# Decoder layer on one core: the softmax operands of the first head group spread ahead of the others, and the first two expert chunks' high products ahead of the low part of x2

### What is the reference?

```python
x = layernorm(x + attn(x))      # per token, head: 8x8 states by a decaying scan, a solve, a gate
x = layernorm(x + xattn(x, ctx))  # 16 heads of 8, 154 context rows, softmax
x = layernorm(x + ffn(x))

def ffn(x):                     # 16 experts, 4 chosen per token, hidden 512, model 128
    dist2 = sum((x[:, :, None, :] - keys) ** 2, -1)
    logits = -dist2 + einsum('bld,ed->ble', x, rw) + rb
    topv, topi = top_k(logits, 4); w = softmax(topv)
    hidden = gelu(einsum('bld,efd->blef', x, w1) + b1)
    exp_out = einsum('blef,edf->bled', hidden, w2) + b2
    return sum(w[..., None] * take(exp_out, topi), axis=2)
```

### Which lines change?

The cast that spreads `mh` into `QS` is cut in two, slice 0 first, and both count up `qm_ready`; the first score product waits for the first count, the sixth for the second. `mh` moves from `Pt`, whose first slice the first exponential overwrites, to `Osb`. After the transposes of x2 of batch 0 one warming product is left out; the first two chunks' products with the high part of x2 are issued as soon as `x2H` and the weights are there, their products with `x2L` after that, then the logits, then chunks 2 and 3 as before.

```diff
-        mh = Pt[:, 0, :].bitcast(F32R)
...
         Osb = sb("Osb", [P, NQ, S])
+        mh = Osb[:, 0, :].bitcast(F32R)
...
             def scores(b, i):
                 qd, st = divmod(i, 5)
                 ahead = 3 - b
-                if i < ahead:
-                    pe.wait_ge(s["qm_ready"], b + 1)
-                else:
+                if i == 0:
+                    pe.wait_ge(s["qm_ready"], 2 * b + 1)
+                elif i == 5:
+                    pe.wait_ge(s["qm_ready"], 2 * b + 2)
+                if i >= ahead:
                     pe.wait_ge(s["p_ready"], 20 * b + i - ahead + 1)
...
             x2_transposes(0)
-            keep_warm(0, 1)
-            logits(0)
             pe.wait_ge(s["rep_used"], 2 * NR)
             pe.wait_ge(s["m_ready"], 2 * NM)
-            for c in range(FC):
+            pe.wait_ge(s["ws_ready"], 1)
+            pe.wait_ge(s["x2H_ready"], 1)
+            for c in range(2):
+                mm(PS[:, h_bank(0, c), :], w1H[:, 0, c * P:(c + 1) * P], x2H[:, 0, :], start=True, stop=False)
+                mm(PS[:, h_bank(0, c), :], w1L[:, 0, c * P:(c + 1) * P], x2H[:, 0, :], start=False, stop=False)
+            pe.wait_ge(s["x2L_ready"], 1)
+            for c in range(2):
+                inc(mm(PS[:, h_bank(0, c), :], w1H[:, 0, c * P:(c + 1) * P], x2L[:, 0, :], start=False, stop=True), "h_ready")
+            logits(0)
+            for c in range(2, FC):
                 up_chunk(0, 0, c)
...
-                step(V.tensor_copy(QS[96:P, :, :], bc(f(mh[96:P, :]), 1, NQ)), "qm_ready")
+                emit(V.tensor_copy(QS[96:P, 0, :], f(mh[96:P, :])), "qm_ready")
+                step(V.tensor_copy(QS[96:P, 1:, :], bc(f(mh[96:P, :]), 1, NQ - 1)), "qm_ready")
```

### What does the profiler show before the change?

The page is one execution under the profiler, slowest core; times in us unless marked ns, Lnnn a source line. Parts: engine busy times, 40 slices in busy tenths (PEclk is TensorE's granted clock), DMA queues, the critical chain, the costliest instruction groups (busy, mean ns, idle before and its releaser), DMA issues. The chain is left out here.

```text
span 410.8 us, 6038 instructions
## 1 busy us (share of the span) xinstructions
PE 351.3 (85%) x1992; PEld 262.3 (64%) x1992; DVE 275.1 (67%) x521; ACT 203.6 (50%) x345; POOL 122.5 (30%) x111
## 2 busy tenths in 40 slices
PE   8996601877979779999997988999999999999994
PEld 4362100222533559999866677459989999999994
DVE  3899999887998899999869776364552322313215
ACT  3572691015347574545458424674856444444442
POOL 5809600000400017645321223003232443434400
PEclk9999655999999999999999989999899999999998
DMA  6000000000410001223111111001131313223221
GB/s 186 26 2 2 0 0 0 0 0 0 104 51 2 2 1 53 94 61 103 53 52 54 51 51 53 0 19 36 51 99 58 103 51 103 83 71 103 62 66 27
DMA packets 17110, 19.82 MB, mean 48 GB/s; under 512 B 6440, under 2 KB 8384, under 8 KB 17088
## 3 DMA queue, kind: packets, MB, share of 16 engines
q1 hardware_dynamic: 17088, 19.55, 15.9%
HBM read 19.01 MB, written 0.52 MB: 48 GB/s over the span
## 5 line engine op out<-in xcount | busy, mean ns | idle before, releaser
L622 PEld LDWEIGHTS PS<-wrep,hid 128*128 128x128 f32 x1024 | 134.8, 193 | 11.1 <-issue 1.4
L905 ACT ACTIVATE hid<-PS,b_sb 128x512 f32<-128x512 f32 x128 | 87.3, 687 | 104.6 <-PE PS L610 104.2
L622 PE MATMUL PS<-wrep,hid 128*128 128x128 f32 x1024 | 136.3, 277 | 0.2 <-ACT hid L905 0.2
L1072 POOL TENSOR_TENSOR w1H<-wrep,onesq 128x512 fp32r<-128x512 f32 x32 | 45.3, 1415 | 248.7 <-PE PS L610 191.7
L608 PE MATMUL PS<-x2H,w1H 128*128 128x512 f32 x128 | 61.9, 484 | 0.0
L1337 DVE SCALAR_TENSOR_TENSOR x<-PS,gslot,x 128x128 f32<-128x128 f32 x56 | 15.8, 344 | 60.2 <-PE PS L622 60.2
L609 PE MATMUL PS<-x2L,w1H 128*128 128x512 f32 x128 | 50.7, 396 | 0.0
L610 PE MATMUL PS<-x2H,w1L 128*128 128x512 f32 x128 | 50.7, 396 | 0.0
L1074 POOL TENSOR_TENSOR w1L<-wrep,w1H 128x512 fp32r<-128x512 f32 x32 | 46.0, 1437 | 2.5
L416 PE MATMUL PS<-xT_sb,wrep 128*128 128x512 f32 x52 | 27.3, 634 | 21.5 <-issue 21.1
L416 PEld LDWEIGHTS PS<-xT_sb,wrep 128*128 128x128 f32 x52 | 9.5, 203 | 29.9 <-issue 28.3
(11 more groups left out here) (235 smaller groups left out, 491.2 us busy)
## 6 DMA issues: line engine op xcount, KB each, us to landing
wrep<-in_w1T SPq DMA_DIRECT2D x32, 256.0 KB, 2.7
wrep<-in_w2T SPq DMA_DIRECT2D x32, 256.0 KB, 2.6
xT_sb<-in_xT SPq DMA_DIRECT2D x2, 256.0 KB, 2.6
x_sb<-in_xTok SPq DMA_DIRECT2D x1, 512.0 KB
b_sb<-in_b1T SPq DMA_DIRECT2D x32, 2.0 KB, 2.4
out<-x_sb SPq DMA_DIRECT2D x2, 256.0 KB, 2.8
xw_sb<-in_xw SPq DMA_DIRECT2D x1, 256.0 KB, 4.3
wqkv_sb<-in_wqkv SPq DMA_DIRECT2D x1, 192.0 KB, 2.4
```

The source lines that it names most:

```text
L622: last = mm(PS[:, y_bank(u) if bank is None else bank, t * P:(t + 1) * P], hid[:, u % 2, c, t * P:(t + 1) * P], w2_sb[:, u % 2, c, :], sta ...
L905: A(hid[:, u % 2, c, :], PS[:, h_bank(b, n), :], ACT.Gelu, bias=b1_sb[:, u % 2, c:c + 1]).then_inc(s["gelu_ready"], 1)
L1072: Gp.tensor_tensor(chunks(w1H), chunks(w1_sb), bc(onesq[:], 1, FC), ALU.mult).then_inc(wh_ready[k], 1)
```

### What were the times without the change?

| what | value |
|---|---|
| measured, median of 3 (lowest, highest) | 414.57 us (414.09, 414.63) |
| profiled execution, its own time | 412.63 us |
| its span | 410.8 us |
| PE busy / DVE busy / ACT busy / POOL busy | 351.3 / 275.1 / 203.6 / 122.5 us |
| PE busy from 155 to 200 us | 45.00 of 45.00 us |
| DVE busy from 155 to 200 us | 43.52 of 45.00 us |
| PE busy from 255 to 275, and from 275 to 292 us | 18.24 of 20.00, 17.00 of 17.00 us |
| ACT's table load ahead of batch 1's exponentials | 1.28 us from 253.00 |
| 15 up-projection products of 512 columns, first to last start | 149.42 to 152.76 us, 0.24 us apart |

### Did it help?

Run time stayed within half a per cent, down by 0.42%.

The kernel with the change takes 0.9958 of the kernel before (95% interval 0.9939 to 0.9978), from 15 runs each with medians of 414.29 and 412.19 us; one run of the change took 714.79 us and is left out of the ratio. The ratio is not the quotient of the two medians, which is 0.9949. It stands for 1.74 us less (0.0042 of 414.29), with an interval from 0.9 to 2.5 us; applied to the 414.57 us of the forecast it gives 412.8 us. The plain median of 412.19 us lies 0.1 us under the range that was given, 412.3 to 414.5 us. The profiled execution took 412.00 us (span 409.8 us), that of before 412.63 us (span 410.8 us). So the profiled run of the kernel before is 1.66 us faster than that kernel's median, and the two profiles differ by less than the timed runs do.

What follows compares the result with a forecast made beforehand. The prediction took chains across engines, not one busy engine, as the bound in three places. 0.25 us up to the solution plus 1.1 us in batch 1 gave 1.35 us, from 414.57 to 413.2 us, range 412.3 to 414.5 us.

Steps and rivals of the forecast that it cites:

- two chains: Up to the solution of batch 1, 0.25 us earlier; from batch 1's cast, 1.1 us earlier; together 1.35 us.
- Batch 0's earlier start: Batch 0's cast: a first quarter takes about 0.35 us, not 1.22, so scores and x2 come about 0.85 us earlier.
- The remaining slices: Batch 0's cast: the remaining 0.9 us of cast fits in VectorE's 1.31 us wait for the first head sum.
- The late logits: After batch 0's x2: six products of 0.24 us ahead start the logits some 0.6 us later relative to x2.
- What survives of batch 0: Elimination start: 0.85 less 0.6 leaves 0.25 us; TensorE's earlier expert products bring nothing of their own.
- Batch 1's cast: In batch 1: first quarter of the 1.80 us cast done 1.3 us earlier, first exponential 1.1 us earlier, reaching the end.
- slow end: Late logits hold up the elimination, batch 0's head start is lost, batch 1's exponentials fall behind: 0.6 us more, 415.2 us.

### Why was the forecast right in the total and wrong in its parts?

The forecast was 1.35 us faster, from two chains: 0.25 us up to the solution of batch 1, and 1.1 us from batch 1's cast. Measured were 1.74 us (ratio 0.9958, interval 0.9939 to 0.9978). The total and its direction agree; the parts do not, and the agreement of the total is in part luck.

**The main cause.** The gain of work that the change makes is batch 1's cut cast: ScalarE's first exponential of batch 1 starts 4.26 us after the last copy of the score maxima in place of 5.06, so 0.80 us earlier, and TensorE, nearly full behind it, keeps that to the high part of x2 within 0.1 us. With this cut alone (and `mh` in its new tile), the kernel took 0.9939 of before (0.9916 to 0.9962), at least as good as the whole; its profile ended 0.9 us before that of the old kernel. With the reorder of products and logits alone it took 1.0034 of before (1.0009 to 1.0059): the reorder is a loss.

**Batch 0's earlier start: right.** A first slice cast by itself was to bring x2 of batch 0 forward by 0.85 us; it came 0.78 us earlier, counted from the last copy of batch 0's score maxima.

**The remaining slices: a wrong size that cost nothing.** The cast of the other three slices was put at 0.9 us and took 1.74 us, more than the 1.22 us of all four before. VectorE made it up in waits that it had anyway: with these slices cast as one and two (0.42 and 0.68 us) x2's low part came at the same distance from the copy, 31.10 against 31.11 us. The Trainium skill, VectorE: DVE Perf Modes, section "Mode 2×_2P — use both read ports for one tensor", says that an fp32 copy between SBUF tiles runs at the double rate if the outermost dimension that is not one is even, or odd and equal for source and destination. The trace agrees for one, two and four slices; three slices, an odd count that the kernel writes alike for source and destination, ran at 1.13 ns a column, four at 0.60, and there the measurement decides.

**The late logits: right.** Six wide products ahead of the logits were to put the router's logits 0.6 us later relative to x2. VectorE's wait for the logits rose from 0.40 to 1.07 us, by 0.67, and with the reorder alone the elimination's first step was 0.67 us and the solution 0.73 us later than before.

**What survives of batch 0: the step that failed first.** The forecast kept 0.25 us (0.85 less 0.6) up to the solution, and took the elimination behind the logits as of fixed length. 0.11 us were left at VectorE's step on the logits, and in the profiles the solution came 0.04 us earlier; with batch 0's bias rows moved in both kernels, it came 0.30 us later with the change than without. The elimination itself, from its first reciprocal to TensorE's taking up the solution, took 52.5 to 52.7 us in the three profiles of the old order in which it set the pace, and 52.8 to 53.0 us in the four of the new one. That its VectorE steps meet GpSimd's weight products at other moments is the likely reason, not a tested one: in the profile of before a step of 768 columns that began ahead of such a product took 0.96 us (at 170.61 us), and the next one, beside it, 1.93 us. So 0.25 us was nothing, or a small loss.

**Batch 1's cast: right mechanism, too large.** 1.1 us had been forecast, on the assumption that the first quarter takes a quarter of 1.80 us. It took 1.00 us, not 0.45, and the first exponential followed its end by 0.60 us, as it had followed the whole cast. A GpSimd product had begun at 253.71 us and ended at 254.98; the cast, issued at 254.26, ended 0.28 us after that. The 1.80 us of the whole cast had the same delay in it: its GpSimd product ended at 253.72, and 1.08 us later the cast was done. In the profile of before:

```profile
252.45 1.27 POOL L1072 TENSOR_TENSOR w1H<-wrep,onesq 128x512 fp32r<-128x512 f32 x1 [10.11 <-PE PS L610]
...
253.00 1.80 DVE L1265 CAST QS<-Pt 32x2048 fp32r<-32x2048 f32 x1
```

Behind GpSimd's product the whole cast needed 1.08 us and the first slice 0.28, and only these 0.80 us could be won. The Trainium skill, SBUF — State Buffer, section "Who interferes with whom", states that a VectorE copy in a two-port mode and a GpSimd instruction take a shared port pair in turn, whoever is second waiting for the whole of the other. The trace agrees: in batch 0, with GpSimd idle, the same 512-column cast took 0.42 us. That batch 1's exponentials would then fall behind the remaining cast, as the forecast feared for its slow end, did not come about: from the first of them to the high part of x2 it took 35.36 us, before 35.27.

**Where the rest of the measured time lies.** The two chains give 0.5 to 0.85 us (0.80 in batch 1, and between 0.04 gained and 0.30 lost up to the solution), under the measured 0.9 to 2.5 us. That the forecast of 1.35 us fits all the same is luck: the surplus comes from a place that it does not price. The profile of the change lacks a stretch in which the profile of before had TensorE at half clock (1.2 GHz): from 295 to 299 us the granted clock was 0.57 before and 1.00 after, and from batch 1's high part of x2 to the end it took 116.33 us before and 114.76 after, 1.57 us that have no part in the forecast.

That the clock counts in timed runs too is indicated by a kernel that moves only batch 0's bias rows away from batch 1's logits, with nothing of the change. It took 0.9958 of before (0.9929 to 0.9988) at a mean granted clock of 0.956 over its 12 runs, where the kernel before had 0.948 over 23, and its profile is at full clock there; from batch 1's first exponential to the end its profile is 1.1 us shorter. With both, the change and that move, the kernel took 0.9966 (0.9938 to 0.9995), also at 0.956: no better, with medians of 411.41 and 411.61 us, where 0.5 us would be left by the chains. So a part of the 1.74 us is argued to be the clock and not the work; the intervals are too wide to say how much. The runs do not all say so: batch 1's cut cast alone gained at a mean clock of 0.949, where the kernel before beside it had 0.950, and by its ratio more than the 0.80 us that its trace shows.

Whether the change keeps that stretch at full clock in most of its runs stays open: the mean clock of its 14 runs is 0.951, and a mean does not tell where the clock fell. What starts such a stretch is open as well. In both profiles twelve products of 16 columns and eight with 16 rows ran back to back just ahead of that place. Of the kernels that have the bias rows there, all three with the reorder were at full clock in their profiles, and all three without it at half clock, but a kernel with the reorder alone was slow in most of its runs. Batch 0's logits show the cost from the other side: with the cut casts alone and the old order of logits, TensorE ran 4 us at 0.57 of full clock behind them in the profiled run, and though VectorE had the solution 2.82 us earlier than before, TensorE reached it 0.26 us later. No run settled that trade.

### What carries over to other kernels?

Before a producer's work is put ahead of a small result, look at who waits for the small result: here a step of 0.22 us on the logits stood in front of 53 us of elimination, and the products moved ahead of them ran on an engine that had to wait for that elimination anyway. Cut a cast so that the first consumer's part is ready first, read the rate of each piece from its own row, and from GpSimd's rows when it can really begin: three slices in one cast took 1.74 us with GpSimd's product beside it and without, while a single slice took 0.42 us without it and up to 1.50 us with it. When a gain is larger than its chain, lay two traces side by side from the same event and subtract stretch by stretch; the surplus can be a stretch at half clock that the diff does not show.

### What was not expected of the hardware?

- A VectorE cast of three slices (1536 columns) took 1.74 us, one of four (2048 columns) 1.22 us, one of two 0.68 us, one of one 0.42 us.
- TensorE counted as busy for 2.98 of 3.00 us, most of it with narrow products (16 columns, or 16 rows), was followed by a stretch with a granted clock of 0.57 at 295 to 299 us; without that stretch the same part took 1.57 us less, nearly as much as the whole change is worth. Busy for 2.97 of 3.00 us with the same products, it kept 1.00 in the profile of the change.
- The median of the kernel before was 414.29 us beside the change and 413.06 and 413.10 us beside the experiments, each over 15 to 23 runs: ratios are only comparable within their own set of runs.
